# Output projection: rounding moved to ScalarE, tiles in pairs, bias on GpSimd, extremes inside the loop

## The edit

ScalarE rounds the attention output a whole batch at a time, in place in `av`, by one activation with scale and bias; VectorE clips a batch in one instruction. Tiles are transposed, copied, projected and scaled in pairs. GpSimd adds the bias of each pair. VectorE takes the extremes of each batch inside the loop, one batch late, and combines eight pairs of values at the end. The loop is unrolled. The copies of the transposed weights stand ahead of the wait for the first reduction. In the last part the addition to the residual no longer holds up the next clip.

```diff
@@ -1143,33 +1143,40 @@
             pst = sb7("pst", [CH, 2, 4], F32)
             diag = sb7("diag", [CH, 2, CH], F32)
             pbr = sb7("pbr", [1, C], F32)
-            psb = sb7("psb", [P, C], F32)
-            pbb = sb7("pbb", [P, C], F32)
+            psb = sb7("psb", [P, 2, C], F32)
+            pbb = sb7("pbb", [P, 2, C], F32)
             pwT = sb7("pwT", [CH, 2, C], F16)
             g2 = sb7("og2", [P, 2], F32)
-            of = sb7("of", [P, 2, C], F32)
-            oq = sb7("oq", [P, 2, C], F16)
-            oT = sb7("oT", [CH, 2, 2, P], F16)
+            ext = sb7("pext", [P, 2, B], F32)
+            rnd = sb7("rnd", [P, 1], F32)
+            oq = [sb7(f"oq{k}", [P, TPB, C], F16) for k in range(2)]
+            oT = [sb7(f"oT{k}", [CH, 2, 2, P], F16) for k in range(2)]
             bps = ps7("bps", [P, 2, 256])
             wtp = ps7("wtp", [CH, 2, 256])
-            otp = [ps7(f"otp{k}", [CH, 2, 512], F16) for k in range(2)]
-            pps = [ps7(f"pps{k}", [P, 512]) for k in range(2)]
+            otp = [ps7(f"otp{k}", [CH, 2, 2, P], F16) for k in range(2)]
+            pps = [ps7(f"pps{k}", [P, 2, 256]) for k in range(2)]
...
-            rnd = sb7("rnd", [P, 1], F32)
-            QN = 8
...
+            HP = TPB // 2
+            PAIRS = B * HP
+            W8 = TPB * C
+            prf = pr[:, :, :].rearrange("p a b -> p (a b)")
+            hf = h0[:, :, :].rearrange("p a b -> p (a b)")
             with nc.Block() as block:
                 @block.sync
                 def _(sp):
@@ -1178,9 +1185,14 @@
 
                 @block.gpsimd
                 def _(g):
-                    for k in range(2):
-                        g.wait_ge(s_stat, k + 4)
-                        g.partition_all_reduce(sc[:, GX:GX + 2], g2[:, :], P, bass.bass_isa.ReduceOp.max).then_inc(s_red, 1)
+                    g.wait_ge(s_stat, 4)
+                    g.partition_all_reduce(sc[:, GX:GX + 2], g2[:, :], P, bass.bass_isa.ReduceOp.max).then_inc(s_red, 1)
+                    for k in range(PAIRS):
+                        g.wait_ge(s_pm, k + 1)
+                        g.tensor_tensor(pr[:, 2 * k:2 * k + 2, :], pr[:, 2 * k:2 * k + 2, :], pbb[:, :, :],
+                                        ALU.add).then_inc(s_pa, 1)
+                    g.wait_ge(s_stat, 5)
+                    g.partition_all_reduce(sc[:, GX:GX + 2], g2[:, :], P, bass.bass_isa.ReduceOp.max).then_inc(s_red, 1)
 
                 @block.vector
                 def _(v):
@@ -1199,64 +1211,66 @@
                     ch.link(v.tensor_reduce(g2[:, 0:1], avf, axis=AX.X, op=ALU.max))
                     ch.link(v.tensor_reduce(g2[:, 1:2], avf, axis=AX.X, op=ALU.min, negate=True))
                     v.sem_inc(s_stat, 1)
+                    v.wait_ge(s_wt, 1)
+                    ch.link(v.tensor_copy(pwT[:, 0, :], wtp[:, 0, 0:C]))
+                    ch.link(v.tensor_copy(pwT[:, 1, :], wtp[:, 1, 0:C]))
+                    v.sem_inc(s_wc, 1)
                     v.wait_ge(s_red, 4)
                     ch.link(v.tensor_scalar(s(T2), s(GX), s(SH), None, ALU.mult))
                     ch.link(v.tensor_scalar(s(T3), s(GN), s(SH), None, ALU.mult))
                     quant_params(ch, v, s(T2), s(T3), SO, IO, TO)
                     ch.link(v.tensor_scalar(s(PMUL), s(IO), s(SH), None, ALU.mult))
+                    v.sem_inc(s_qo, 1)
                     v.wait_ge(s_bc, 1)
-                    ch.link(v.tensor_scalar(psb[:, :].rearrange("p (c m) -> p c m", c=2), bps[:, :, 0:CH], s(SO), None,
-                                            ALU.mult))
+                    for k in range(2):
+                        ch.link(v.tensor_scalar(psb[:, k, :].rearrange("p (c m) -> p c m", c=2), bps[:, :, 0:CH], s(SO), None,
+                                                ALU.mult))
+                    v.sem_inc(s_qo, 1)
                     v.wait_ge(s_bc, 2)
-                    ch.link(v.tensor_copy(pbb[:, :], bps[:, :, :].rearrange("p a b -> p (a b)")[:, 0:C]))
-                    v.sem_inc(s_oq, 1)
-                    v.wait_ge(s_wt, 1)
-                    ch.link(v.tensor_copy(pwT[:, 0, :], wtp[:, 0, 0:C]))
-                    ch.link(v.tensor_copy(pwT[:, 1, :], wtp[:, 1, 0:C]))
-                    v.sem_inc(s_wc, 1)
-                    first = ch.n
-                    PER = 2 * TPB
-                    with v.Fori(0, B) as b:
-                        ch = Chain(v, s_ch, b * PER + first)
-
-                        def integers(t):
-                            src = av[:, ds(b * H, H), t, :]
-                            dst = of[:, t % 2, :].rearrange("p (h d) -> p h d", h=H)
-                            ch.link(v.tensor_scalar(dst, src, s(PMUL), ROUND, ALU.mult, ALU.add))
-
-                            v.wait_ge(s_ot, b * TPB + t + 1)
-                            v.tensor_scalar(oq[:, t % 2, :], of[:, t % 2, :], -ROUND, s(TO), ALU.add,
-                                            ALU.min).then_inc(s_oq, 1)
-                        integers(0)
-                        integers(1)
-                        for t in range(TPB):
-                            v.wait_ge(s_pp, b * TPB + t + 1)
-                            ch.link(v.tensor_tensor(pr[:, ds(b * TPB + t, 1), :], pps[t % 2][:, 0:C].rearrange("p (a c) -> p a c", a=1),
-                                                    psb[:, :].rearrange("p (a c) -> p a c", a=1), ALU.mult))
-                            v.sem_inc(s_pf, 1)
-                            v.tensor_tensor(pr[:, ds(b * TPB + t, 1), :], pr[:, ds(b * TPB + t, 1), :],
-                                            pbb[:, :].rearrange("p (a c) -> p a c", a=1), ALU.add).then_inc(s_of, 1)
-                            if t + 2 < TPB:
-                                integers(t + 2)
-                        assert ch.n == PER
-                    v.wait_ge(s_of, NT)
-                    ch = Chain(v, s_ch, first + B * PER)
-                    prf = pr[:, :, :].rearrange("p a b -> p (a b)")
-                    ch.link(v.tensor_reduce(g2[:, 0:1], prf, axis=AX.X, op=ALU.max))
-                    ch.link(v.tensor_reduce(g2[:, 1:2], prf, axis=AX.X, op=ALU.min, negate=True))
+                    for k in range(2):
+                        ch.link(v.tensor_copy(pbb[:, k, :], bps[:, :, :].rearrange("p a b -> p (a b)")[:, 0:C]))
+
+                    def integers(b):
+                        v.wait_ge(s_of, b + 1)
+                        if b >= 2:
+
+                            v.wait_ge(s_ot, (b - 1) * HP)
+                        v.tensor_scalar(oq[b % 2][:, :, :].rearrange("p t (h d) -> p h t d", h=H), av[:, b * H:(b + 1) * H, :, :],
+                                        -ROUND, s(TO), ALU.add, ALU.min).then_inc(s_oq, 1)
+
+                    def scaled(k):
+                        v.wait_ge(s_pp, k + 1)
+                        v.tensor_tensor(pr[:, 2 * k:2 * k + 2, :], pps[k % 2][:, :, 0:C], psb[:, :, :], ALU.mult).then_inc(s_pm, 1)
+
+                    def extremes(b):
+                        w = slice(b * W8, (b + 1) * W8)
+                        v.wait_ge(s_pa, (b + 1) * HP)
+                        ch.go(v.tensor_reduce(ext[:, 0, b:b + 1], prf[:, w], axis=AX.X, op=ALU.max))
+                        ch.go(v.tensor_reduce(ext[:, 1, b:b + 1], prf[:, w], axis=AX.X, op=ALU.min))
+                    integers(0)
+                    for b in range(B):
+                        if b + 1 < B:
+                            integers(b + 1)
+                        for u in range(HP):
+                            scaled(b * HP + u)
+                            if u == 1 and b:
+                                extremes(b - 1)
+                    extremes(B - 1)
+                    ch.join()
+                    ch.link(v.tensor_reduce(g2[:, 0:1], ext[:, 0, :], axis=AX.X, op=ALU.max))
+                    ch.link(v.tensor_reduce(g2[:, 1:2], ext[:, 1, :], axis=AX.X, op=ALU.min, negate=True))
                     v.sem_inc(s_stat, 1)
                     v.wait_ge(s_red, 5)
                     quant_params(ch, v, s(GX), s(GN), SP_, IP, TP)
                     v.sem_inc(s_qp, 1)
-
-                    hf = h0[:, :, :].rearrange("p a b -> p (a b)")
-                    for q in range(QN):
-                        w = slice(q * NT * C // QN, (q + 1) * NT * C // QN)
-
+                    for q in range(B):
+                        w = slice(q * W8, (q + 1) * W8)
                         v.wait_ge(s_pq, q + 1)
-                        ch.link(v.tensor_scalar(prf[:, w], prf[:, w], -ROUND, s(TP), ALU.add, ALU.min))
-                        ch.link(v.scalar_tensor_tensor(out=hf[:, w], in0=prf[:, w], scalar=s(SP_), in1=hf[:, w],
-                                                       op0=ALU.mult, op1=ALU.add))
+                        v.tensor_scalar(prf[:, w], prf[:, w], -ROUND, s(TP), ALU.add, ALU.min).then_inc(s_pc, 1)
+                        v.wait_ge(s_pc, q + 1)
```

(83 more changed lines are left out.)

## The program it belongs to

```python
def fq_act(x, bits=BITS_A):
    xmin = x.min()
    xmax = x.max()
    scale = jnp.maximum((xmax - xmin) / (2.0 ** bits - 1.0), 1e-08)
    zp = jnp.round(-xmin / scale)
    q = jnp.clip(jnp.round(x / scale) + zp, 0.0, 2.0 ** bits - 1.0)
    return ((q - zp) * scale, scale)
...
out = jnp.einsum('bhnm,bhmd->bhnd', attn, v)
out = out.transpose(0, 2, 1, 3).reshape(B, N, C)      # 8, 1024, 192
out, _ = fq_act(out)
pw = fq_weight(proj_w)
out = jnp.einsum('bnc,mc->bnm', out, pw) + proj_b
out, _ = fq_act(out)
return out
...
h = h + _L0_attn_ref(_layernorm(h, axis=-1), ...)
```

## Baseline

| what | value |
|---|---|
| median of 3 runs | 5329.33 us (5329.15 to 5329.56) |
| the profiled execution's own time | 5326.92 us |
| its span in the profile | 5325.3 us |
| busy: PE, DVE, ACT, POOL | 78%, 85%, 66%, 14% of the span |
| mean granted TensorE clock | 0.602 of full speed |
| from the first reduction over `av` (line 1199) to the router's first instruction | 4201.65 to 4401.92 us |

### One profiled run, no edit

One profiled execution on the slowest core, in us unless ns is written; L12 is line 12 of the kernel. 1 busy time (PEld: TensorE's weight loads), 2 busy tenths in 40 slices (PEclk: granted clock), 3 DMA queues, 4 the chain that ended last, 5 costly groups with the idle time before them and its releaser, 6 DMA issues. The chain is left out here.

```text
span 5325.3 us, 72768 instructions
## 1 busy us (share of the span) xinstructions
PE 4159.9 (78%) x17358; PEld 1681.6 (32%) x17359; DVE 4551.3 (85%) x9026; ACT 3508.9 (66%) x3635; POOL 758.0 (14%) x821
## 2 busy tenths in 40 slices
PE   3376788788688888888888888888888435799999
PEld 1122111111122222222222222222222115686678
DVE  6853999999899999999999999999999875535555
ACT  2155444444499999999999999999999422111111
POOL 4000222222100000000000000000000000530045
PEclk9975555555555555555555555555555555899999
DMA  3012000000033333333333333333333206222233
GB/s 55 6 30 44 7 7 7 7 7 7 5 78 78 75 79 76 76 79 75 78 79 75 78 78 75 78 77 77 78 75 78 45 0 188 73 64 77 77 97 99
DMA packets 914556, 324.95 MB, mean 61 GB/s; under 512 B 829110, under 2 KB 900960, under 8 KB 914208
## 3 DMA queue, kind: packets, MB, share of 16 engines
q1 hardware_dynamic: 893000, 283.40, 22.4%
q0 software_dynamic: 21504, 40.93, 3.1%
HBM read 61.52 MB, written 61.36 MB: 23 GB/s over the span
## 5 line engine op out<-in xcount | busy, mean ns | idle before, releaser
L974 PE MATMUL rem<-lev,ident 128*128 128x512 f16 x1536 | 952.2, 620 | 443.2 <-ACT sq L1022 442.5
L1078 DVE SCALAR_TENSOR_TENSOR ex<-sq,sc,pw 128x1024 f32<-128x1024 f32 x768 | 982.8, 1280 | 40.7 <-ACT sq L1022 21.2
L975 PE MATMUL rem<-halv,mident 128*128 128x512 f16 x1536 | 973.4, 634 | 0.0
L1040 ACT ACTIVATE ex<-ex,esum 128x1024 f32<-128x1024 f32 x768 | 876.7, 1142 | 0.0
L1022 ACT ACTIVATE sq<-rem,sc 128x1024 f32<-128x1024 f32 x768 | 847.6, 1104 | 8.1 <-PE rem L975 8.1
L1054 ACT ACTIVATE rat<-ex 128x2048 uint16<-128x2048 f32 x384 | 733.7, 1911 | 19.6
L985 PE MATMUL scp<-st 16*128 16x512 f16 x1536 | 723.1, 622 | 27.0 <-DMA st<-qk_scr 26.5
L713 ACT ACTIVATE dab<-sdf 128x1024 f32<-128x1024 f32 x384 | 393.2, 1024 | 511.6 <-PE sdf L691 511.6
L739 DVE CUSTOM_DVE_ANT_0 sums<-sps,dab 128x512 f32<-128x512 f32 x768 | 509.9, 716 | 20.1 <-ACT dab L713 20.1
L974 PEld LDWEIGHTS rem<-lev,ident 128*128 128x128 f16 x1536 | 195.6, 127 | 1039.2 <-ACT sq L1022 767.8
L1068 DVE TENSOR_SCALAR a<-scp,sc,nbst 128x1024 int16<-128x1024 f32 x384 | 513.8, 1338 | 5.5 <-PE scp L985 5.5
(11 more groups left out here) (273 smaller groups left out, 5645.1 us busy)
## 6 DMA issues: line engine op xcount, KB each, us to landing
xs_scr<-zero SPq DMA_DIRECT2D x17, 768.0 KB, 6.7
xr<-xs_scr SPq DMA_DIRECT2D x136, 96.0 KB, 2.0
ys_scr<-yo SPq DMA_DIRECT2D x136, 96.0 KB, 1.6
qk_scr<-qk SPq DMA_DIRECT2D x128, 48.0 KB, 1.7
st<-qk_scr SPq DMA_DIRECT2D x96, 64.0 KB, 2.0
st<-qk_scr POOLq DMA_DIRECT2D x96, 64.0 KB, 2.3
trb<-rmu SPq DMA_TRANSPOSE x384, 3.7
x_scr<-xT SPq DMA_DIRECT2D x16, 384.0 KB, 3.5
```

The lines of the kernel that those rows point to most:

```text
L974: pe.matmul(rem[:, cs], ident16[:, :], lev[m % 2][:, t, cs], start=True, stop=False)
L975: ins = pe.matmul(rem[:, cs], mident[:, :], halv[m % 2][:, t, cs], start=False, stop=True)
L1040: act.activation(ex[m][:, t, :], ex[m][:, t, :], ACT.Ln, scale=esum[m][:, 1, t:t + 1]).then_inc(s_ln, 1)
L1078: v.scalar_tensor_tensor(out=ex[m][:, t, :], in0=sq[t][:, :], scalar=s(KAPPA), in1=pw2[m][:, t, :].bitcast(BF16), op0=ALU.add, op1=ALU.mul ...
```

## Forecast, written ahead of the run

VectorE was taken to bound the stage: 54.1 us of work plus 2.5, 3 and 1 us make about 61 us against 141.3, a gain of 80 us, with perhaps 0.5 us each from clips and copies: 5248 us, between 5238 and 5262.

## Measured

The kernel now needs 1.5% less time.

| | before | changed |
|---|---|---|
| median | 5329.24 us (5329.15 to 5329.56, 4 runs) | 5248.03 us (5245.61 to 5249.61, 4 runs) |
| the profiled execution's own time | 5326.92 us | 5249.61 us |
| its span | 5325.3 us | 5248.0 us |
| second reduction over `av` to the router's first instruction | 187.28 us (4214.64 to 4401.92) | 107.71 us (4215.53 to 4323.24) |
| VectorE's first loop instruction to the end of the extremes | 141.35 us (4233.34 to 4374.69) | 59.97 us (4234.57 to 4294.54) |

The ratio is 0.9847, 95% interval 0.9836 to 0.9859: 81.2 us less.

The account below looks back on a forecast made before the run.

Parts of the forecast that it names:

- the loop with the extremes: VectorE's loop plus the two whole reductions after it: 141.3 us before, about 61 us forecast, a gain of 80 us.
- the clips at the end: Last clips of the stage, which keep their order: perhaps 0.5 us gained.
- VectorE sets the pace: Where the change acts, VectorE bounds the time; it loses rounding and bias and gets larger instructions.
- The sum of VectorE's work: Work left on VectorE in the new loop: scalings 17.9, clips 8.2 and reductions 28.0 us, 54.1 us in all.
- The scalings: VectorE in the new loop: 32 scalings of 384 elements, 0.56 us each, 17.9 us.
- the reductions: VectorE's extremes in the new loop: 16 reductions of 1536 elements, an estimated 1.75 us each, 28.0 us.
- The clips: VectorE in the new loop: 8 clips of 1536 elements, 1.02 us each as the last clip shows, 8.2 us.
- Filling, gaps and the last bias: Added to VectorE's work: 2.5 us to fill the pipeline, 3 us of gaps, 1 us for the last bias.
- GpSimd's addition: Bias of each pair on GpSimd: 0.85 us for 384 elements, 27 us in all, beside VectorE.
- TensorE, at most 1.84 us a pair: TensorE in the new loop: at most 59 us in all, close to VectorE but not above it.
- The copies of the weights moved ahead: Earlier copies of the weights: perhaps 0.5 us gained.
- The clock as the strongest way to end slower: TensorE's dense work after the stage: a time-tied clock rise gives back some 40 us; slower overall had chance 0.02.

## Afterwards

### Why the prediction was right

The forecast was 5248 us, the measured median 5248.03 us. That close a hit is partly luck: single executions lie up to 2.4 us from the median, and steps that were missed cancel. In the two executions compared, the loop with the extremes became 81.4 us shorter where 80 were forecast, and the clips at the end gave 0.9 us; the start of the loop came 0.3 us later and the second reduction over the partitions 2.3 us later, both against the forecast. Together, but for rounding, these are the 79.6 us by which the stage became shorter.

The main cause. VectorE set the pace of the stage before and after. Before, it was the pace of its short instructions and of the gaps between them: it was busy for 80 of the loop's 115 us, and of its waits 17.6 us were for TensorE, most of them at the batch borders. After, it was its work alone. Its loop with the two extremes went from 141.35 to 59.97 us. Most of the gain does not need the move of work to other engines; fewer and longer instructions on VectorE, and work that is ready when it gets there, give it: with the rounding and the bias back on VectorE and the extremes back behind the loop the kernel took 5263.3 us, so 64.7 us of the 81.2 remained. By steps, each measured on a kernel of its own:

| step | kernel, us | gain, us |
|---|---|---|
| kernel before | 5328.5 | |
| loop unrolled, no break at the batch borders | 5309.0 | 19.5 |
| rounding and clip a batch per instruction, TensorE a tile ahead | 5269.4 | 39.6 |
| tiles in pairs | 5263.3 | 6 |
| rounding to ScalarE, bias to GpSimd, extremes into the loop | 5248.0 | 15.3 to 16.5 |

The last gain is a range because the kernel before took 5329.2 us beside the changed kernel and 5328.0 us beside the one with pairs. The gains hold in this order: how much the move of work would have given while VectorE still handled one tile at a time was not tried.

The second step is the size of the instructions above all: 128 roundings and clips of 192 elements are 40.6 us of VectorE's time in the kernel before (315 and 320 ns each), 16 of 1536 elements are 16.3 us. With it VectorE's work in the loop fell by 24.7 us of the 38.2 us that this step took from the loop. The rest were gaps between its instructions, 16.9 us in the unrolled kernel and 2.5 us behind this step. Of these, 3.8 us were waits for TensorE, none behind it, and the gap between a scaling and its bias, in which VectorE waits for its own scaling, fell from 9.3 to 2.2 us in all. How much of the gaps the earlier start of the transposes took away, and how much the plainer semaphores on VectorE, was not tried apart. The step also holds the two small changes at the ends of the stage, 0.9 us gained and 0.5 us lost.

Point by point.

- VectorE sets the pace. Right for the new loop; for the old one too, if the gaps between its short instructions are counted to it. Any part put back alone made the kernel slower: the bias 8.9 us, the rounding 8.1 us, the extremes behind the loop 6.1 us. The three together cost only 15.3 us, less than their sum of 23.1. Two reasons stand in the traces: a rounding put back beside GpSimd's additions took 1.32 us on average and without them 1.02, and with the extremes alone put back behind the loop GpSimd's additions ran in one piece for 34.18 us and VectorE waited 5.33 us for the last.
- The sum of VectorE's work, 54.1 us. Measured 55.0. The scalings were 16.6 us instead of 17.9, the reductions 27.9 instead of 28.0, the clips 10.5 instead of 8.2.
- The clips were the mis-sized term. They were priced from a clip in the last part, where GpSimd is idle, 1.02 us. Beside GpSimd's additions five of the eight took 1.51 us, and all took 1.02 us again with the bias back on VectorE. The Trainium skill, "SBUF — State Buffer", section "Who interferes with whom", says that VectorE's copies and tensor_scalar in a two-port mode and GpSimd exclude each other for a whole instruction, while tensor_reduce never contends; the trace agrees, for the clips beside GpSimd took 0.5 us longer and the reductions beside it kept their 1.74 us.
- Filling, gaps and the last bias, 6.5 us together. The waits were 5.5 us for TensorE and 1.6 us for the last addition, 7.1 us; the sum holds. The gaps that were feared are the other way round: VectorE's instructions overlap at their ends by some 0.1 us, so the 55.0 and 7.1 us fitted into 59.97, 2 us less.
- GpSimd's addition, 0.85 us, 27 us in all. Most took 1.00 us, on average 1.13 us, 35.3 us in all; it stayed beside VectorE, as said, but for the 1.6 us at the end.
- TensorE, at most 1.84 us a pair. Where VectorE waited for it, a pair took 1.06 us at a granted clock of 0.50; the bound was loose and harmless.
- Not foreseen: GpSimd needed 2.46 us from the known extremes to the start of its reduction over the partitions, against 0.16 us before. With no additions on GpSimd it was 0.16 us again.
- The copies of the weights moved ahead, 0.5 us of gain. Missed: the loop began 6.09 us after the reduction over `av` ended, against 5.75 before. In their new place the copies held up the first step of the quantizer (1.05 us after that reduction, 0.55 before), and scale and bias are now written twice for the pairs.
- The clips at the end, 0.5 us. They gave 0.9 us (25.0 to 24.2 us from the quantizer to the last of them).
- The clock as the strongest way to end slower. It did not happen. In the kernel before TensorE began the dense work at 4561.90 us and the granted clock was 0.88 in 4565 to 4570 us; in the changed one it began at 4483.35 us and the clock was 0.56 in 4485 to 4490 and 1.00 from 4490. The rise came with the work, not at a time of its own. The stages behind took 1.4 us more in the one pair of executions compared.

### What to carry to other kernels

Before moving work off the busiest engine, count its instructions: 128 operations of 192 elements at 0.32 us became 16 of 1536 at 1.02 us, and that with an unrolled loop and pairs of tiles was worth four times what the move of work to other engines and into the loop added on top. A reduction that an engine can take in pieces while others run is worth little (6 us here) where that engine is already full. Price an instruction that will run beside GpSimd from rows in which GpSimd is busy, and look at what follows GpSimd's last instruction when it changes from one kind of operation to another.

### What the hardware showed that was not expected

- GpSimd takes long to change from additions to its reduction over the partitions. In the changed kernel a pool configuration instruction stands at 4290.9 us and the reduction starts at 4297.00, 6.1 us later; with the rounding back on VectorE it was 5.5 us (4299.8 to 4305.28). Where 26 us lay between the last addition and the reduction, nothing was seen of it (0.19 us after the extremes), and with no additions on GpSimd the instruction does not stand there. The Trainium skill, "GPSIMD Engine Reference", section "Instruction dispatch", gives about 6 us, measured 5.95, for the first call of a freshly loaded kernel, with no instruction shown for it; the trace agrees in size with its 6.1 and 5.5 us, and what the engine does in them no run here shows.
- The register work of a hardware loop held up VectorE between a rounding and its clip: 0.44 us from start to start, with a register instruction of 57 ns between them, against 0.35 us and none when the loop is unrolled.
- TensorE's granted clock rose inside the new loop: 0.83 of full speed over 4241 to 4249 us, back at 0.50 by 4257 us. With the extremes outside the loop it was 1.00 in every window from 4245 to 4265 us. Neither moved the end, as VectorE in the one and GpSimd in the other set the pace.
